# Head attention on one core: the value product of a whole 512-query chunk, two key tiles behind, and a new order of scores and maxima

## The chip, the cores and the metric

The kernel runs on one NeuronCore of a Trainium2 chip. Its engines are TensorE (PE; its weight loads are shown apart as PEld), VectorE (DVE), ScalarE (ACT), GpSimd (POOL) and the queue that issues the DMAs (SP). The metric is the device time of one execution in microseconds (us), lower is better. Times are medians of a few runs of the same program. Most executions agree within 0.3%.

## The reference

Two transformer layers over x of 8 batches, 1024 rows, 128 columns. The part that matters here is the attention of the first layer: 16 heads of width 8, with a running maximum over blocks of 64 keys.

```
Q, K, V = split_heads(x @ q_w.T), split_heads(x @ k_w.T), split_heads(x @ v_w.T)   # 8 x 16 x 1024 x 8
for each block of 64 keys:
    scores = einsum('bhqd,bhkd->bhqk', Q, K_blk) * SCALE
    m_new  = maximum(m, scores.max(-1));   corr = exp(m - m_new)
    p      = exp(scores - m_new)
    l      = p.sum(-1) * corr + p.sum(-1)
    out    = out * corr + p @ V_blk
out = out / l;   x = layernorm(x + out @ out_w.T + out_b)
```

Then come a gated MLP with three matrix stages, a causal attention with one head, and a mixture of 16 small experts, each followed by a layer norm. The change does not touch them.

## The kernel before

**Stages.** `head_attention` does the 16 heads of all 8 batches and takes the first 1476 us of the trace. The rest of the kernel, `mlp_causal_experts`, comes after it.

**Units.** A unit is one chunk of 512 queries (CH) of one group of 4 heads (G). There are 8 units to a batch and 64 in all. A unit has 8 key tiles of 128 keys. This document calls the work of one key tile a step, so a unit is 8 steps and the stage has 512.

**What a step computes.** PE makes four score tiles, one for each head h = 0 to 3 (`score_tile`, L487): 128 keys by 512 queries, one matmul each, with a depth of 34 rows. Heads 0 and 2 sit on the rows from partition 0, heads 1 and 3 on the rows from partition 64 (`head_rows`). ACT takes the exponential of each (L415) and writes it to `prob`, which holds two key tiles. PE multiplies them by the values (`values`, L500): four matmuls, one for each head, each on its own 32 columns of the array, into one accumulator `acc`. They are plain f32 and show in the trace as two weight loads and two matmul records each. In the same step PE makes two max tiles for a later unit (`max_pair`, L477): 128 queries by 512 keys for two heads, one on each half of the rows. DVE reduces each one (L325, L328). Those maxima enter the scores as extra rows of the queries (`q_st`), so that the exponential needs no further input.

**PSUM.** Max tiles have two buffers, `max_ps[0]` and `max_ps[1]`. Max tile s waits in `max_pair` until DVE has reduced tile s-2. Score tiles rotate through `ring`, three banks. The order in which the banks are taken is the list TURNS: four scores for each key tile, and one more turn after key tiles 1, 3 and 6 ("p", a projection piece for the next batch) and after key tile 4 ("n", a transpose of the maxima). The extra turns keep their place in the rotation also in units that do not use them. `wait_bank` waits until the last user of that bank has been read: for a score, until its exponential is done. A turn takes bank number (index modulo 3).

**Order on PE.** It is written out by hand in `batch`: max tile, two scores, max tile, values of the first 256 queries of the key tile one step behind, two scores, values of the last 256 queries of it. At the end of key tile 4 the maxima of the next unit are transposed (`turn_max`, L507), after POOL has split them (L290 to L294). A projection piece (`project`, L460 and L463) comes at the end of its key tile. There are six pieces for each of the 7 batches that follow the first, 42 in all: key tiles 1, 3 and 6 of unit 1, key tile 3 of unit 2, and key tiles 1 and 3 of unit 5 (one unit earlier for the pieces of units 1 and 2 in the first batch).

**The others.** ACT writes key tile t of `prob` only when the values of key tile t-2 are done (`pv_done`). DVE reduces the two max tiles of each step, ends the maxima of a unit (`row_maxima`, L336 and L338) after the last one, which stands in key tile 3, copies `acc` (L345) after the second max tile of the next unit, and once a batch inverts the denominators. PE waits for `max_placed` ahead of each unit.

## Time and profile before

| | us |
|---|---|
| median of three runs | 2565.77 (2564.88 to 2566.11) |
| the profiled execution, its own time | 2563.74 |
| span of its trace | 2562.0 |
| PE busy | 2455.4 (96%) |
| DVE busy | 1764.9 (69%) |
| ACT busy | 1703.8 (67%) |

The mean granted clock of PE is 0.98 of full speed. A matmul's record runs from its start to the modelled end of its result, so that matmuls in a row overlap in the records and a busy PE is not a PE at its peak. What the profile says of order and waits is therefore read from starts. A weight load (PEld) is the first instruction of a matmul and the one that carries its waits. "<-issue" behind an idle time means that the profile shows nothing that was waited for. In the head stage, which is the first 23 of 40 slices of the span, the page shows PE at 9 tenths, DVE at 8 to 9 and ACT at 8.

### The profile page before, as it was taken

To read this page: it belongs to the slowest core of one execution; us is meant where nothing else is said; L and a number is where in the kernel's file an instruction comes from. 1 tells how busy PE (TensorE), PEld (TensorE's weight loads), DVE (VectorE), ACT (ScalarE), POOL (GpSimd) and SP (SyncE) were. 2 spreads that over 40 slices of the span, in tenths; PEclk is the share of its full clock that TensorE was granted. 3 is DMA by queue.
4 is the path that set the end of the run, shared out by engine and by line. 5 is a ranking of instruction groups with operands and counts; after the bars stand their busy time and mean duration, and the time that the engine had idled before them with its cause. 6 is when DMAs were issued, how large, how long until landed. Compare 5 with 4: busy or idle time off the path is not lost. (4 is left out here: it accounts for less than half of the span.)

```text
span 2562.0 us, 43946 instructions
## 1 busy us (share of the span) xinstructions
PE 2455.4 (96%) x16846; PEld 1206.2 (47%) x16846; DVE 1764.9 (69%) x2997; ACT 1703.8 (67%) x3068; POOL 316.5 (12%) x497
## 2 busy tenths in 40 slices
PE   5999999999999999999999999999999999999986
PEld 2444344444443443443444345555565656555565
DVE  5889888888988898898899522444444444444465
ACT  1788888888888888888888834556464645555543
POOL 0100100101101001001000010111112121212121
PEclk6999999999999999999999999999999999999988
DMA  6221211301211212113010110000000000000000
GB/s 171 81 70 42 89 40 33 107 22 49 89 31 42 90 48 91 40 33 105 23 33 16 30 28 26 13 13 13 13 13 21 13 21 13 21 1 9 1 9 25
DMA packets 56848, 104.33 MB, mean 41 GB/s; under 512 B 8464, under 2 KB 33200, under 8 KB 54448
## 3 DMA queue, kind: packets, MB, share of 16 engines
q1 hardware_dynamic: 56640, 101.52, 13.8%
q8 instruction: 134, 2.20, 0.4%
q14 instruction: 74, 0.61, 0.1%
HBM read 56.90 MB, written 43.55 MB: 39 GB/s over the span
## 5 line engine op out<-in xcount | busy, mean ns | idle before, releaser
L415 ACT ACTIVATE prob<-pair 128x512 f32<-128x512 f32 x2048 | 1111.3, 595 | 253.4 <-PE pair L487 228.4
L325 DVE TENSOR_REDUCE blk_max<-pair 128x2 f32<-128x1024 f32 x512 | 626.2, 1223 | 156.2 <-PE pair L477 147.5
L500 PE MATMUL pair<-prob,v_pad 128*32 128x256 f32 x8192 | 655.0, 391 | 6.7 <-ACT prob L415 0.6
L328 DVE TENSOR_REDUCE blk_max<-pair 128x16 f32<-128x1024 f32 x512 | 621.7, 1214 | 0.0
L477 PE MATMUL pair<-k_stack,q_stack 34*128 34x512 f32 x2048 | 531.2, 463 | 24.1 <-DMA q_stack<-z_scr 12.8
L487 PE MATMUL pair<-q_stack,k_stack 34*128 34x512 f32 x2048 | 542.6, 456 | 0.3
L487 PEld LDWEIGHTS pair<-q_stack,k_stack 34*128 34x128 f32 x2048 | 250.8, 184 | 271.4 <-ACT prob L415 217.3
L477 PEld LDWEIGHTS pair<-k_stack,q_stack 34*128 34x128 f32 x2048 | 214.8, 186 | 243.6 <-issue 177.3
L500 PEld LDWEIGHTS pair<-prob,v_pad 128*32 128x32 f32 x8192 | 161.3, 108 | 310.4 <-issue 158.8
L1364 ACT ACTIVATE hid<-pair,w_g 128x512 f32<-128x512 f32 x128 | 88.0, 688 | 275.3 <-PE pair L1534 274.1
L1534 PE MATMUL pair<-gated,w_h 128*128 128x512 f32 x512 | 230.2, 594 | 0.0
L1534 PE MATMUL pair<-hid,w_h 128*128 128x512 f32 x512 | 229.7, 593 | 0.0
L1524 PE MATMUL pair<-x1T,w_w 128*128 128x512 f32 x256 | 127.8, 621 | 20.6 <-ACT silu L1355 14.1
L1534 PEld LDWEIGHTS pair<-hid,w_h 128*128 128x128 f32 x512 | 93.9, 190 | 99.8 <-issue 99.0
L1534 PEld LDWEIGHTS pair<-gated,w_h 128*128 128x128 f32 x512 | 93.2, 190 | 96.9 <-issue 93.4
L290 POOL TENSOR_TENSOR max_parts<-row_max,zeros 128x16 fp32r<-128x16 f32 x64 | 14.2, 222 | 962.4 <-DVE row_max L338 962.4
L1140 DVE SCALAR_TENSOR_TENSOR pre_d<-pair,row_inv,X 128x128 f32<-128x128 f32 x64 | 22.5, 351 | 138.3 <-PE pair L1608 89.8
L1068 DVE SCALAR_TENSOR_TENSOR gated<-pair,w_s,silu 128x512 f32<-128x512 f32 x64 | 47.9, 749 | 98.1 <-PE pair L1524 71.8
L1124 DVE TENSOR_TENSOR pair<-pair,mask 128x128 f32<-128x128 f32 x64 | 19.1, 298 | 133.4 <-PE pair L1572 133.3
L1390 ACT ACTIVATE pT<-pair 128x512 f32<-128x512 f32 (+2 forms) x96 | 43.6, 489 | 77.2 <-PE pair L1581 77.0
L1355 ACT ACTIVATE silu<-pair,w_s 128x512 f32<-128x512 f32 x64 | 44.0, 687 | 62.2 <-PE pair L1524 62.1
L1524 PEld LDWEIGHTS pair<-x1T,w_w 128*128 128x128 f32 x256 | 41.6, 191 | 91.3 <-ACT silu L1355 46.0
(188 smaller groups left out, 2310.7 us busy)
## 6 DMA issues: line engine op xcount, KB each, us to landing
q_stack<-q_scr SPq DMA_DIRECT2D x64, 256.0 KB
k_stack<-k_scr SPq DMA_DIRECT2D x64, 256.0 KB
q_scr<-X SPq DMA_DIRECT2D x7, 2048.0 KB, 6.9
k_scr<-X SPq DMA_DIRECT2D x14, 1024.0 KB, 10.3
X<-in_xT SPq DMA_DIRECT2D x8, 512.0 KB, 5.0
q_stack<-maxT SPq DMA_DIRECT2D x256, 4.0 KB
o_scr<-oT SPq DMA_DIRECT2D x256, 16.0 KB
inv<-r_scr SPq DMA_DIRECT2D x16, 256.0 KB, 3.3
```

Source lines behind the costliest of these rows:

```text
L325: dve.tensor_reduce(blk_max[:, u % 2, heads, q, 0], max_ps[half][:, :].rearrange("p (e k) -> p e k", e=2), AX_X, ALU.max).then_inc(max_tak ...
L328: dve.tensor_reduce(blk_max[:, u % 2, heads, q, 1:NBLK], max_ps[half][:, :].rearrange("p (e n k) -> p e n k", e=2, k=KBLK), AX_X, ALU.max) ...
L415: act.activation(prob[:, tile % 2, h, :], ring[bank_of(("s", tile * G + h))][:, :], ACT.Exp, scale=SCALE0).then_inc(exp_done, 1)
L477: mm = pe.matmul(max_ps[half][:, e * CH:(e + 1) * CH], q_st[g][rows, pair, q0:q0 + P], k_st[g][rows, pair, half * CH:(half + 1) * CH], sta ...
L487: pe.matmul(ring[bank_of(turn)][:, :], k_st[g][rows, h // 2, tile * P:(tile + 1) * P], q_st[g][rows, h // 2, part * CH:(part + 1) * CH], s ...
L500: mm = pe.matmul(acc[32 * h:32 * h + 32, cols], v_pad[g % 2][:, tile, h, :], prob[:, tile % 2, h, cols], start=(tile == 0 and half == 0), ...
L1068: dve.scalar_tensor_tensor(gated[:, n, :], banks.bank(name), scales["s2"][:, n:n + 1], silu[:, n % 2, :], ALU.mult, ALU.mult).then_inc(ban ...
L1355: act.activation(silu[:, n % 2, :], banks.bank(name), ACT.Silu, scale=scales["s1"][:, n:n + 1]).then_inc(banks.release(name), 1)
L1364: act.activation(dst[:, m, :], banks.bank(name), ACT.Gelu, scale=scale[:, m:m + 1]).then_inc(banks.release(name), 1)
L1390: act.activation(pT[i % 2][:, p * QT:p * QT + n, :].rearrange("p a b -> p (a b)"), banks.bank(name)[:, 0:n * P], ACT.Copy).then_inc(banks. ...
L1524: pe.matmul(banks.take(pe, name), w[:, n * P:(n + 1) * P], x1T[:, :], start=True, stop=True).then_inc(banks.full(name), 1)
L1534: mm = pe.matmul(bank, w[:, i, m * P:(m + 1) * P], src[:, i, :], start=(i == 0), stop=(i == MC - 1))
```

## The change

- `values` works on all 512 queries of a key tile in one block of four matmuls, where it had two blocks of 256 queries.
- The block is that of the key tile two steps behind, and stands at the start of the step. It was one step behind, in two places.
- The rest of the step is now two scores, max tile, one score, max tile, one score. The second max tile takes its two heads in the order 1, 0.
- The last two key tiles are multiplied behind the loop. `prob` keeps its two buffers, and the waits of ACT on `pv_done` stay as they are.

```diff
-            def values(b, unit, u, tile, half):
+            def values(b, unit, u, tile):
...
                 for h in range(G):
-                    mm = pe.matmul(acc[32 * h:32 * h + 32, cols], v_pad[g % 2][:, tile, h, :], prob[:, tile % 2, h, cols],
-                                   start=(tile == 0 and half == 0), stop=(tile == NT - 1 and half == 1), skip_group_check=True)
+                    mm = pe.matmul(acc[32 * h:32 * h + 32, :], v_pad[g % 2][:, tile, h, :], prob[:, tile % 2, h, :],
+                                   start=(tile == 0), stop=(tile == NT - 1), skip_group_check=True)
...
-                        ahead_max(0)
+                        if tile >= 2:
+                            values(b, unit, u, tile - 2)
+                        elif not (first and u == 0):
+                            values(b, unit - 1, u - 1, NT + tile - 2)
                         score_tile(b, u, tile, 0, last)
                         score_tile(b, u, tile, 1, last)
-                        ahead_max(1)
-                        values_before(0)
+                        ahead_max(0, (0, 1))
                         score_tile(b, u, tile, 2, last)
+                        ahead_max(1, (1, 0))
                         score_tile(b, u, tile, 3, last)
-                        values_before(1)
                         if tile == 4 and not (last and u == UNITS - 1):
                             wait_bank(("n", 0), b, u, last)
                             turn_max(unit + 1)
...
-            for half in range(2):
-                values(B - 1, B * UNITS - 1, UNITS - 1, NT - 1, half)
+            for tile in range(NT - 2, NT):
+                values(B - 1, B * UNITS - 1, UNITS - 1, tile)
```

The instructions of PE in one plain step of the kernel before, from one first max tile to the next. L477 is a max tile, L487 a score, L500 the values; `pair` is PSUM, and `exp_done` and `max_taken` are the counts of ACT and DVE:

```order
L477 MATMUL pair<-k_stack,q_stack 128x512 [waits max_taken]
L477 MATMUL pair<-k_stack,q_stack 128x512
L487 MATMUL pair<-q_stack,k_stack 128x512 [waits exp_done] x2
L477 MATMUL pair<-k_stack,q_stack 128x512 [waits max_taken]
L477 MATMUL pair<-k_stack,q_stack 128x512
L500 MATMUL pair<-prob,v_pad 32x256 [waits exp_done]
L500 MATMUL pair<-prob,v_pad 32x256 x3
L487 MATMUL pair<-q_stack,k_stack 128x512 [waits exp_done] x2
L500 MATMUL pair<-prob,v_pad 32x256 [waits exp_done]
L500 MATMUL pair<-prob,v_pad 32x256 x3
```

The same step of the changed kernel, where the values stand at L499:

```order
L499 MATMUL pair<-prob,v_pad 32x512 [waits exp_done]
L499 MATMUL pair<-prob,v_pad 32x512 x3
L487 MATMUL pair<-q_stack,k_stack 128x512 [waits exp_done] x2
L477 MATMUL pair<-k_stack,q_stack 128x512 [waits max_taken]
L477 MATMUL pair<-k_stack,q_stack 128x512
L487 MATMUL pair<-q_stack,k_stack 128x512 [waits exp_done]
L477 MATMUL pair<-k_stack,q_stack 128x512 [waits max_taken]
L477 MATMUL pair<-k_stack,q_stack 128x512
L487 MATMUL pair<-q_stack,k_stack 128x512 [waits exp_done]
```

The second block of values is gone, and all four scores now stand between two blocks of values. The fourth score stands last, directly ahead of the next values.

The end of key tile 4 and the start of key tile 5 in the kernel before, on PE, with the transpose of the maxima (L507):

```order
L487 MATMUL pair<-q_stack,k_stack 128x512 [waits exp_done] x2
L500 MATMUL pair<-prob,v_pad 32x256 [waits exp_done]
L500 MATMUL pair<-prob,v_pad 32x256 x3
L507 MATMUL pair<-ident,max_parts 48x128 [waits max_split,exp_done]
L477 MATMUL pair<-k_stack,q_stack 128x512 [waits max_taken]
```

The same place in the changed kernel, where the transpose is L505:

```order
L477 MATMUL pair<-k_stack,q_stack 128x512 [waits max_taken]
L477 MATMUL pair<-k_stack,q_stack 128x512
L487 MATMUL pair<-q_stack,k_stack 128x512 [waits exp_done]
L505 MATMUL pair<-ident,max_parts 48x128 [waits max_split,exp_done]
L499 MATMUL pair<-prob,v_pad 32x512 [waits exp_done]
L499 MATMUL pair<-prob,v_pad 32x512 x3
```

The transpose stood between values and a max tile and now stands between the fourth score and the values. The projection pieces move in the same way.

## Rows read from the trace of the kernel before

**Rows 1.** The page's costliest group: busy us, mean ns | idle before, releaser.

```profile
L415 ACT ACTIVATE prob<-pair 128x512 f32<-128x512 f32 x2048 | 1111.3, 595 | 253.4 <-PE pair L487 228.4
```

**Rows 2.** Waits from 100 to 1400 us: total, times, longest.

```profile
PEld pair L487 <- ACT prob L415: 197.9, 528, 0.4
```

**Rows 3.** Timeline of two steps and the next one's copy: start, length, what.

```profile
608.26 0.50 PE L477 MATMUL pair<-k_stack,q_stack 34*128 34x512 f32 x2
608.60 0.39 PE L487 MATMUL pair<-q_stack,k_stack 34*128 34x512 f32 x2
...
609.15 0.64 PE L500 MATMUL pair<-prob,v_pad 128*32 128x256 f32 x8
...
609.72 0.51 PE L487 MATMUL pair<-q_stack,k_stack 34*128 34x512 f32 x2
...
610.73 0.49 PE L477 MATMUL pair<-k_stack,q_stack 34*128 34x512 f32 x2
...
611.39 0.18 PEld L487 LDWEIGHTS pair<-q_stack,k_stack 34*128 34x128 f32 x1 [0.30 <-ACT prob L415]
...
613.62 0.51 PE L477 MATMUL pair<-k_stack,q_stack 34*128 34x512 f32 x2
...
616.44 0.68 DVE L345 COPY oT<-pair 128x512 f32<-128x512 f32 x1
```

**Rows 4.** Timeline of weight loads, the transposes of four units in a row.

```profile
583.74 0.10 PEld L507 LDWEIGHTS pair<-ident,max_parts 128*48 128x48 f32 x1 [0.41 <-issue]
...
605.38 0.10 PEld L507 LDWEIGHTS pair<-ident,max_parts 128*48 128x48 f32 x1 [0.41 <-issue]
...
628.27 0.10 PEld L507 LDWEIGHTS pair<-ident,max_parts 128*48 128x48 f32 x1 [0.41 <-issue]
...
651.91 0.10 PEld L507 LDWEIGHTS pair<-ident,max_parts 128*48 128x48 f32 x1 [0.41 <-issue]
```

**Rows 5.** Timeline in the last unit, where no max tiles are made.

```profile
1469.63 0.66 PE L727 MATMUL pair<-ident,x 128*128 128x128 f32 x4
...
1470.22 0.50 PE L487 MATMUL pair<-q_stack,k_stack 34*128 34x512 f32 x2
...
1470.82 2.06 ACT L415 ACTIVATE prob<-pair 128x512 f32<-128x512 f32 x4 [0.57 <-PE pair L487]
...
1472.93 0.18 PEld L487 LDWEIGHTS pair<-q_stack,k_stack 34*128 34x128 f32 x1 [0.29 <-ACT prob L415]
...
1473.36 0.16 PEld L500 LDWEIGHTS pair<-prob,v_pad 128*32 128x32 f32 x8 [0.25 <-issue]
```

**Rows 6.** Timeline in the MLP, f32 matmuls of 512 columns in a row.

```profile
1489.83 0.19 PEld L1534 LDWEIGHTS pair<-gated,w_h 128*128 128x128 f32 x1 [0.24 <-issue]
1490.26 0.19 PEld L1534 LDWEIGHTS pair<-gated,w_h 128*128 128x128 f32 x1 [0.24 <-issue]
```

**Rows 7.** Timeline of DVE around the end of a unit's maxima.

```profile
601.68 1.22 DVE L328 TENSOR_REDUCE blk_max<-pair 128x16 f32<-128x1024 f32 x1
...
603.43 1.22 DVE L325 TENSOR_REDUCE blk_max<-pair 128x2 f32<-128x1024 f32 x1
604.56 1.22 DVE L328 TENSOR_REDUCE blk_max<-pair 128x16 f32<-128x1024 f32 x1
```

**Rows 8.** Timeline of POOL at the same place, the last part of the split.

```profile
604.01 0.22 POOL L294 TENSOR_TENSOR max_parts<-row_max,max_parts 128x16 f32<-128x16 f32 x1
```

**Rows 9.** Timeline of PE around a projection piece.

```profile
618.75 1.12 PE L460 MATMUL pair<-X,w_q 128*128 128x512 f32 x2
619.80 0.51 PE L477 MATMUL pair<-k_stack,q_stack 34*128 34x512 f32 x2
```

**Rows 10.** Weight loads of all transposes (ns, then first and last start).

```profile
L507 PEld LDWEIGHTS pair<-ident,max_parts x64: 101/102/116, 46.2 to 1446.7; 128*48 128x48 f32 x64
```

**Rows 11.** Timeline at the end of the stage, the last values.

```profile
1475.60 1.07 PE L500 MATMUL pair<-prob,v_pad 128*32 128x256 f32 x16 [0.60 <-ACT prob L415]
```

More of the change, by code:

```diff
@@ L465, in project, with max_pair @@
                 mm.then_inc(projected, 1)
-            def max_pair(n, unit, u, s):
+            def max_pair(n, unit, u, s, order=(0, 1)):
                 g, part = u % UNITS // 2, u % 2
@@ L474, in max_pair @@
                 q0 = part * CH + q * P
-                for e in range(2):
+                for e in order:
                     rows = head_rows(2 * pair + e)
@@ L488, in score_tile @@
                           q_st[g][rows, h // 2, part * CH:(part + 1) * CH], start=True, stop=True).then_inc(scored, 1)
[L490 removed]
+            def values(b, unit, u, tile):
                 g = u % UNITS // 2
[L493 to L494 removed]
+                if tile == 0:
                     wait(pe, acc_copied, unit)
```

14 lines of the change are left out of this document (3 added, 11 removed).

## The prediction, made before the changed kernel had run

> **What bounds the kernel now.** I read the page first: ACT spends 1111.3 us on the exponentials of the head stage, and sits idle ahead of them for 228.4 us until a score comes [rows 1]. Then the waits of the stage: PE's scores wait for an exponential 528 times, 197.9 us in all [rows 2]. So PE, which looks full, stands still for a part of the time. The step by step timeline shows where. The first step runs from 608.26 to 610.73, 2.47 us. The second runs to 613.62, 2.89 us, and in it the load of the second score waits until 611.39 for ACT [rows 3]. The reader is to see that the two steps have the same work. They differ by the turns of the three-bank ring. Where TURNS has an extra turn ahead of a key tile (tiles 2, 5 and 7), the second score takes the bank of the last score of the step before and must wait for the newest exponential. Elsewhere it takes an older one.
>
> The transposes give the length of a unit: 605.38 - 583.74 = 21.64 us for one with no projection piece [rows 4]. All 64 lie between 46.2 and 1446.7 [rows 10].
>
> **The price of PE's blocks, from starts.** A max tile, two scores and a max tile: 609.15 - 608.26 = 0.89. A block of values of 256 queries: 609.72 - 609.15 = 0.57 [rows 3]. A single score that waited, up to the values behind it: 1473.36 - 1472.93 = 0.43 [rows 5]. The second half of the scores costs about as much as a block of its own, 0.43 or 0.44. Sum: 0.89 + 0.57 + 0.44 + 0.57 = 2.47, the undisturbed step. One more of the same kind between two others on the same rows costs 0.23 (two lie in the 0.89, behind a first one of 0.34 [rows 3] and ahead of an end of 0.32).
>
> **The change, part by part.** *Values in one block.* The trace has no value matmul of 512 columns. Two f32 passes of 256 columns now fit in 0.57, and one pass of 512 columns takes 1490.26 - 1489.83 = 0.43 [rows 6], so each of the two passes grows by half of that, 0.215. The block takes 0.57 + 0.43 = 1.00, where two blocks took 1.14. The lower bound is two passes with nothing around them, 0.86. The upper one is 1.14, no gain at all. I take 1.00, the nearest rows put together. By itself this is 0.14 us a step, and PE changes four times between 34-row and 32-column work before and twice after.
>
> *The four scores between two value blocks.* PE alone would need 0.89 + 0.23 = 1.12 for two max tiles and four scores in a row, and 1.12 + 1.00 = 2.12 for the step. But score 3 takes the bank of score 0 of the same key tile, three turns back, in each step, as no extra turn stands inside a tile. Before, a max tile and a value block stood between the first two scores and the last two, and hid that wait. Now it is a ring: score 0 can start only behind the values, score 3 waits for score 0's exponential, and the next values wait behind score 3 in PE's order. Its length:
> - start of score 0 to start of its exponential, 1470.82 - 1470.22 = 0.60 [rows 5];
> - the exponential, 0.595 [rows 1];
> - its end to the load that waits for it: four from 1470.82 end at 1472.88, PE goes on at 1472.93, 0.05 [rows 5];
> - score 3 to the values, 0.43;
> - values to the next score 0, 1.00.
>
> That is 2.67 us (0.595 taken for the first term too, 0.60 being rounded). ACT has nothing else to do when score 0 comes: its fourth exponential begins at about 2.08 of the step and ends at 2.67, ahead of the next score 0's result. So 8 steps take 21.36, where the old unit took 21.64 with its transpose and with its three long steps. The extra turns cost nothing any more: the second score waits to 0.05 at most.
>
> *DVE.* Two reductions take 1.13 each in a row (604.56 - 603.43) [rows 7]: 2.27 of 2.67. The first begins at 0.34 + 0.39 + 0.05 = 0.78 of the step, the second at 1.92. The second max tile may be issued at 0.94 before it delays score 3, and it is free at 0.58. The end of the unit's maxima adds 1.75 - 1.13 = 0.62 [rows 7] and the copy of `acc` about as much [rows 3], so both fit. `pv_done` of a unit's last key tile comes a step later, but DVE reaches the copy later still, at 0.39 of key tile 1, so the copy doesn't wait. The order 1, 0 in the second max tile puts score 3 behind head 1 and score 2 beside it. It costs nothing and saves nothing, as score 3 waits anyhow.
>
> *The transpose.* From the start of the last reduction to the end of the split: 604.01 + 0.22 - 601.68 = 2.55, and 0.05 to PE [rows 7, 8]. In key tile 3 it starts at 1.92, so PE can transpose at 4.52. It gets there at 2.67 + 1.67 = 4.34 (score 3 at 1.24, then 0.43). That is a wait of 0.18, where before there was none, and the transpose itself, 0.22 as before (it ran ahead of a max tile, and I take the same ahead of values). Unit: 21.36 + 0.40 = 21.76, against 21.64. That is +0.12 times 64 units, +8, less 0.12 in the three units of each batch that have a piece at key tile 3 and reach the transpose late, -3: **+5 us**.
>
> *The projection pieces.* One takes 619.80 - 618.75 = 1.05 [rows 9]. It now stands inside the ring, between score 3 and the values, and its own bank comes free 0.06 after PE gets there: 1.11. Before, it filled the time that the long steps lost anyway. The unit with two pieces takes 628.27 - 605.38 = 22.89, 1.25 over a plain one, 0.63 for each piece; the next has two pieces and the denominators' inverse on DVE, and takes 651.91 - 628.27 = 23.64, so that the inverse costs 0.75 [rows 4]. 42 pieces times (1.11 - 0.63): **+20 us**. I leave the inverse at its 0.75.
>
> *Start and end.* The first two steps have no values. The last 11 steps, behind the last transpose, make no max tiles and ran faster than the others. They took 1475.60 - 1446.67 = 28.9 to the last values [rows 10, 11], with two blocks of the MLP in them, one of 1470.22 - 1469.63 = 0.59 [rows 5] and one that I estimate at 1.05 like a piece. The ring doesn't ask for max tiles and stays at 2.67: 0.22 + 1.00 + 10 x 2.67 + 2.72 + 1.64 = 32.3, and the last block is 0.14 shorter. **+3 us**.
>
> Sum: 5 + 20 + 3 = +28 on the execution's own 2563.7, 2592. The median of the runs is 2 us above that execution: **2594 us**, 1.1% slower.
>
> The Trainium skill ("Perfetto Trace Analysis", Identifying the Most-Contended Engine) says that a gap which repeats on the engine that should be full can mean too few buffers in PSUM for the next tile. Rows 2 agree with it, and it speaks against this change: the work is denser, and the ring still has three banks.
>
> **The rivals.**
> *DVE or PE becomes the bound, and the kernel gets faster.* If the ring were not closed (the exponential reaching score 3 in time), the step would be the larger of PE's 2.12 and DVE's 2.27. DVE needs 16 x 1.13 + 0.62 + 0.68 = 19.4 a unit, 2.2 less than now, times 63: -139, 2427 us. For it: ACT has 25% to spare. Against: score 3's wait is in the code, and score 0 to score 3 is 1.24 by rows while PE brings only 0.79 of work between them. It decides from the point where the exponential comes 0.45 us sooner. The Trainium skill ("TensorEngine Tiling (Array Packing)", Key Properties) says that a change of tiling mode, not of tile, drains the array. By that rule alone, two drains fewer would bring the step to this rival's price.
> *The two cancel.* If the ring is 0.04 us shorter and the pieces hide half of what I charge, the time stays at 2561 to 2571.
> *The long value block brings nothing.* At 1.14 the ring is 2.81, 0.14 times 512 more: 2665 us. Against: passes of 512 columns run at 0.43 in the MLP, with no loss.
>
> **How the numbers follow.** The forecast has 0.75, with a range of its own of 2578 to 2610 (0.03 us of the ring is 15 us). The faster rival has 0.09, cancelling 0.09, the dear value block 0.07. To leave out no more than 2 in 10 the range takes in the cancelling case and a part of the upper side: 2564 to 2620. This kernel's measurements can tell 0.2%, 5 us, from no change. Faster 0.09; same 0.10, with a little of the forecast's lower end; slower 0.81.
>
> **What would show it.** In a plain step the start of values to the start of values is 2.67 in every step, not 2.47 and 2.9 by turns. Score 3's load waits for ACT about 0.45 us in each of 512 steps, and the waits of L487 for ACT rise above 200 us. Values to score 0 is 1.00. The transpose waits for POOL about 0.2. A step with a piece takes 3.8. The stage ends at about 1503. Wrong would be: a step under 2.6, score 3 waiting for nothing, or DVE without gaps.

## The result and the profile after

The changed kernel takes 2642.3 us in the median of four executions, 3.0% more than the 2565.3 of the kernel before. The four lie far apart: 2606.0, 2636.8, 2647.8 and 2658.8, where the kernel before stays within 2559 to 2566. The ratio is 1.022, with a 95% interval of 1.015 to 1.029; it is taken over the two executions that count as undisturbed, 2606.0 and 2636.8, but as the disturbance is a part of this result, I give the single times where they matter. The forecast was 2594 us with a range of 2564 to 2620. The direction was right, the size was not, and the median lies outside the range. Only the lowest of the four lies inside it.

The page of the changed kernel, from its execution of 2647.8 us (span 2646.0). First the granted clock of TensorE in 40 slices of the span, then costly groups, in the columns of [rows 1]:

```profile
PEclk6999999999999997599999869999999999999988
...
L415 ACT ACTIVATE prob<-pair 128x512 f32<-128x512 f32 x2048 | 1058.7, 603 | 397.3 <-PE pair L487 397.2
...
L487 PEld LDWEIGHTS pair<-q_stack,k_stack 34*128 34x128 f32 x2048 | 300.3, 191 | 712.6 <-ACT prob L415 604.8
...
L499 PE MATMUL pair<-prob,v_pad 128*32 128x512 f32 x4096 | 576.6, 637 | 0.0
```

ACT now waits 397 us for scores, where it waited 228 [rows 1]. The weight loads of the scores sit idle 605 us until an exponential ends. The clock falls twice, around the 16th slice and at the end of the head stage. In the kernel before it was 9 tenths or more from the second slice to the 38th.

A plain step of the changed kernel (start, length, what):

```profile
607.86 0.54 PE L487 MATMUL pair<-q_stack,k_stack 34*128 34x512 f32 x2
...
608.44 0.39 PE L487 MATMUL pair<-q_stack,k_stack 34*128 34x512 f32 x1
608.46 2.06 ACT L415 ACTIVATE prob<-pair 128x512 f32<-128x512 f32 x4 [0.61 <-PE pair L487]
...
609.11 0.18 PEld L487 LDWEIGHTS pair<-q_stack,k_stack 34*128 34x128 f32 x1 [0.35 <-ACT prob L415]
...
609.54 0.16 PEld L499 LDWEIGHTS pair<-prob,v_pad 128*32 128x32 f32 x8 [0.25 <-ACT prob L415]
609.54 1.07 PE L499 MATMUL pair<-prob,v_pad 128*32 128x512 f32 x8
...
610.53 0.18 PEld L487 LDWEIGHTS pair<-q_stack,k_stack 34*128 34x128 f32 x2 [0.84 <-ACT prob L415]
```

Read it as the ring of the prediction. Score 0 starts at 607.86 and its exponential at 608.46, 0.60 later. Score 3's load goes at 609.11, 0.65 after that: the exponential and 0.05. The values follow at 609.54, 0.43 later. They end at 610.53, 0.99 later, with the next score 0. The sum is 2.67. Every plain step at full clock has it; the short and long steps of [rows 3] are gone. The idle time ahead of score 3's load is 0.35 in this step and 0.48 or 0.49 in most of the others.

Now the same steps at the low clock, some 430 us later:

```profile
1041.58 1.94 PE L499 MATMUL pair<-prob,v_pad 128*32 128x512 f32 x8
...
1045.71 1.93 PE L499 MATMUL pair<-prob,v_pad 128*32 128x512 f32 x8
```

They are 4.13 us long. The stretches of that execution, with the granted clock in the third column from the right:

```profile
960.00:1024.00 64.00, 62.10 (x358) 24.32 (x354) 55.64 (x54) 47.78 (x94) 6.86 (x10) 0.98 0.20 49
1022.00:1120.00 98.00, 98.00 (x376) 39.06 (x374) 57.26 (x55) 48.42 (x95) 6.71 (x12) 0.50 0.17 58
1122.00:1140.00 18.00, 17.72 (x110) 7.51 (x114) 15.17 (x16) 13.67 (x28) 0.58 (x3) 1.00 0.26 62
1508.00:1530.00 22.00, 20.40 (x68) 6.50 (x60) 1.29 (x2) 10.38 (x20) 0.38 (x1) 0.50 0.03 6
```

The low level is 1.2 GHz, half of 2.4. The fall in the middle begins just before 1022 and ends just after 1120, 99 us later. What stands ahead of it, on DVE and on PE:

```profile
1019.63 0.95 DVE L618 RECIPROCAL sums<-sums 128x128 f32<-128x128 f32 x1
...
1021.72 0.19 PEld L477 LDWEIGHTS pair<-k_stack,q_stack 34*128 34x128 f32 x2 [0.87 <-DVE blk_max L328]
```

L618 is the inverse of the denominators, which DVE makes once a batch. The second max tile of that step waits for DVE behind it, and the clock falls within a third of a microsecond of that wait's end. The section on what stays open comes back to this place.

The transposes of all units (ns, first and last start), to be set beside [rows 10]:

```profile
L505 PEld LDWEIGHTS pair<-ident,max_parts x64: 101/102/116, 46.8 to 1507.1; 128*48 128x48 f32 x64
```

From the first transpose to the last it is 1460.3 us, where it was 1400.5: +59.8 us. The rest of the added 84 us of span, 24.2 us, lies behind the last transpose.

### The profile page after: what moved, and what is told of

The parts are those of the page before. It is cut to its first block and busy times, and to the rows that moved or that the text cites. A ratio compares the mean times of both kernels' runs of the same rounds, so it can differ in the third digit from the quotient of the medians.

```text
span 2646.0 us, 35753 instructions
## 1 busy us (share of the span) xinstructions
PE 2509.9 (95%) x12750; PEld 1206.2 (46%) x12750; DVE 1770.4 (67%) x2997; ACT 1649.5 (62%) x3068; POOL 315.2 (12%) x497
## 5 line engine op out<-in xcount | busy, mean ns | idle before, releaser
L415 ACT ACTIVATE prob<-pair 128x512 f32<-128x512 f32 x2048 | 1058.7, 603 | 397.3 <-PE pair L487 397.2
L487 PE MATMUL pair<-q_stack,k_stack 34*128 34x512 f32 x2048 | 738.9, 489 | 27.6 <-ACT prob L415 5.7
L487 PEld LDWEIGHTS pair<-q_stack,k_stack 34*128 34x128 f32 x2048 | 300.3, 191 | 712.6 <-ACT prob L415 604.8
L499 PE MATMUL pair<-prob,v_pad 128*32 128x512 f32 x4096 | 576.6, 637 | 0.0
L477 PE MATMUL pair<-k_stack,q_stack 34*128 34x512 f32 x2048 | 464.0, 424 | 24.8 <-DMA q_stack<-z_scr 12.3
L477 PEld LDWEIGHTS pair<-k_stack,q_stack 34*128 34x128 f32 x2048 | 246.2, 194 | 59.1 <-DVE blk_max L328 26.2
L1518 PE MATMUL pair<-x1T,w_w 128*128 128x512 f32 x256 | 128.7, 625 | 20.6 <-ACT silu L1349 14.1
L499 PEld LDWEIGHTS pair<-prob,v_pad 128*32 128x32 f32 x4096 | 82.3, 110 | 137.4 <-ACT prob L415 65.2
```

The costliest lines, as they stand in the source:

```text
L415: act.activation(prob[:, tile % 2, h, :], ring[bank_of(("s", tile * G + h))][:, :], ACT.Exp, scale=SCALE0).then_inc(exp_done, 1)
L477: mm = pe.matmul(max_ps[half][:, e * CH:(e + 1) * CH], q_st[g][rows, pair, q0:q0 + P], k_st[g][rows, pair, half * CH:(half + 1) * CH], sta ...
L487: pe.matmul(ring[bank_of(turn)][:, :], k_st[g][rows, h // 2, tile * P:(tile + 1) * P], q_st[g][rows, h // 2, part * CH:(part + 1) * CH], s ...
L499: mm = pe.matmul(acc[32 * h:32 * h + 32, :], v_pad[g % 2][:, tile, h, :], prob[:, tile % 2, h, :], start=(tile == 0), stop=(tile == NT - 1 ...
L1518: pe.matmul(banks.take(pe, name), w[:, n * P:(n + 1) * P], x1T[:, :], start=True, stop=True).then_inc(banks.full(name), 1)
```

## The experiments

In the diffs, `+` and `-` are against the kernel that is named.

### The changed kernel again (measured twice)

No edit.

> The changed kernel once more, as it is. Its first trace shows every step at 2.66 to 2.67 us where TensorE's granted clock is 1.00, and 4.13 us in a stretch of 99 us where it is 0.5 to 0.6; the clock of its four runs lies between 0.948 and 0.977, and the time falls as it rises. Theory 1 (ring and clock): the ring of score 0, its exponential, score 3 and the values costs some 28 us and is there in each run, and what is above 2592 is clock: each run lands on one line through (0.948, 2659) and (0.977, 2606), so 1.8 us for each 0.001 of clock. Theory 2 (the clock was an accident of those runs): this time the clock is 0.983 as in the kernel before, and all runs are at 2590 to 2597.

> The changed kernel again in five rounds, beside the next run on the same chip. Of its eight executions so far three are at 2604 to 2606 and five at 2637 to 2659. If its clock falls by chance of the execution, a part of these six is again above 2630.

Measured: 2605.2, 2603.8, 2646.5 and 2658.8, then 2603.2, 2646.5, 2613.1, 2604.3, 2608.1 and 2658.7. Of all 14 executions of this program seven are above 2630 and seven between 2603 and 2613, on each of two chips and beside a kernel before that never left 2559 to 2567. The clock's fall is no accident of one session. It comes and goes with the execution. The time falls as the mean granted clock rises, as the first theory has it: 0.948 goes with 2659 us, 0.954 with 2647, 0.972 with 2613 and 0.978 with 2603 to 2604. No execution came to 2590 to 2597, as the second theory wanted.

The trace of the execution of 2605.2 had no fall in the middle. Its transposes:

```profile
L505 PEld LDWEIGHTS pair<-ident,max_parts x64: 101/102/114, 46.8 to 1470.7; 128*48 128x48 f32 x64
```

and its stretches, the head stage and the last unit:

```profile
60.00:1460.00 1400.00, 1362.60 (x8159) 546.42 (x8161) 1228.05 (x1188) 1056.48 (x2090) 117.15 (x244) 1.00 0.19 55
1472.00:1500.00 28.00, 25.38 (x96) 7.97 (x92) 5.04 (x17) 14.07 (x28) 1.22 (x2) 0.59 0.02 4
```

Without the fall, the first to the last transpose takes 1423.9 us, +23.4 on the kernel before. My terms for that stretch were +5 and +20. The fall in the other execution made the same stretch 36 us longer. By its steps I get the same: 99 us at 4.13 instead of 2.67 us lose 99 x (1 - 2.67 / 4.13) = 35.

But behind the last transpose this execution still has 2603.4 - 1470.7 = 1132.7 us, where the kernel before has 1115.3. That is +17.4, and I had forecast +3. The clock of 0.59 stands right there, in the steps without max tiles. The last block of values starts 41.0 us behind the last transpose, where it was 28.9 [rows 10, 11]. So 12.1 of the 17.4 lie in the 11 steps, and the other 5.3 behind them, where the clock is still low at first (0.66 from 1506 to 1530).

### The wait filled with duplicates

Against the changed kernel. It only adds work: each step computes score 2 twice and head 1 of the second max tile twice.

```diff
-                for e in order:
+                for e in ((1, 1, 0) if order == (1, 0) else order):
...
-                pe.matmul(ring[bank_of(turn)][:, :], k_st[g][rows, h // 2, tile * P:(tile + 1) * P],
+                for _ in range(2 if h == 2 else 1):
+                    mm = pe.matmul(ring[bank_of(turn)][:, :], k_st[g][rows, h // 2, tile * P:(tile + 1) * P],
...
+                mm.then_inc(scored, 1)
```

> The changed kernel with two matmuls more in each step, in the time in which score 3 waits: score 2 is computed twice into the same bank, and head 1 of the second max tile twice. The results are the same, it is only more work. Theory 1 (the clock falls because TensorE stands still some 0.45 us in each step): the step stays at 2.67, since both fit ahead of 1.24 us, where score 3's exponential comes, the clock stays at 1.00 through the head stage, and the time is 2590 to 2597 in every run, less than the changed kernel's with more work. Theory 2 (the clock falls for another cause, such as the long value blocks, or by chance): stretches of low clock as before, 2606 to 2659. Theory 3 (the duplicates do not fit): the step grows to 2.75 to 2.9, 2635 to 2710 with no low clock.

Measured: 2608.5 us in the median (2605.1, 2609.2, 2607.9, 2613.0). The step:

```profile
605.93 0.19 PEld L488 LDWEIGHTS pair<-q_stack,k_stack 34*128 34x128 f32 x2 [0.84 <-ACT prob L415]
...
607.17 0.18 PEld L488 LDWEIGHTS pair<-q_stack,k_stack 34*128 34x128 f32 x1 [0.25 <-ACT prob L415]
...
608.60 0.19 PEld L488 LDWEIGHTS pair<-q_stack,k_stack 34*128 34x128 f32 x2 [0.84 <-ACT prob L415]
```

Still 2.67, with score 3 at 1.24. So there was room for two more matmuls in a plain step, and that shows that TensorE itself doesn't set its length. Over the whole stage they are not quite free: from the first transpose to the last (47.1 to 1476.3) it takes 1429.2 us, 5.3 more than without them. The highest of the four executions is 2613.0. It missed the 2590 to 2597 that I had expected, since the low clock behind the last transpose was there all the same (0.61 from 1480 to 1500).

Nor is the clock at 1.00 throughout the stage. It falls once in this trace, again right behind the inverse on DVE, and is back within 4 us:

```profile
477.27 0.95 DVE L620 RECIPROCAL sums<-sums 128x128 f32<-128x128 f32 x1
...
478.00:480.00 2.00, 1.51 (x10) 0.85 (x6) 2.00 (x3) 1.58 (x3) 0.00 (x0) 1.00 0.00 0
481.00:484.00 3.00, 3.00 (x11) 0.64 (x12) 1.03 (x3) 0.60 (x1) 1.69 (x4) 0.50 0.00 0
485.00:495.00 10.00, 10.00 (x69) 4.46 (x68) 8.75 (x8) 7.85 (x17) 2.20 (x1) 1.00 0.40 161
```

### The value block in two halves, in one place (measured twice)

Against the changed kernel.

```diff
-                for h in range(G):
-                    mm = pe.matmul(acc[32 * h:32 * h + 32, :], v_pad[g % 2][:, tile, h, :], prob[:, tile % 2, h, :],
+                for half in range(2):
+                    cols = slice(half * (CH // 2), (half + 1) * (CH // 2))
+                    for h in range(G):
+                        mm = pe.matmul(acc[32 * h:32 * h + 32, cols], v_pad[g % 2][:, tile, h, :], prob[:, tile % 2, h, cols],
...
```

> The changed kernel with its value block cut back into two blocks of 256 queries, one right behind the other in the same place. The ring theory says that the value block is part of the ring with its whole length: it grows from 1.00 to about 1.11 to 1.14 us (no change of tiling between the halves, so the end of 0.11 may be paid once: then 1.02 to 1.05), and the step from 2.67 by the same amount, to 2.69 at the least and 2.81 at the most: +10 to +72 us on the changed kernel. The rival (the values are hidden and score 3's wait sets the step whatever the values take): the step stays at 2.67.

> The kernel with the value block in two halves, one behind the other, in five rounds. Its step was 2.67 as that of the changed kernel, so nothing is lost by the halves, and its four executions lay at 2607 to 2615, none high. If matmuls of 512 columns in the value block are what lets the clock fall in the middle of the stage, none of these six is above 2630. If its low times were luck, about half are.

Measured: 2608.7 us (2606.7, 2606.8, 2614.9, 2610.7), and the second time 2607.8 (four executions, 2606.2 to 2614.9). The block, from its start to the next score 0:

```profile
604.72 1.07 PE L501 MATMUL pair<-prob,v_pad 128*32 128x256 f32 x16
605.72 0.50 PE L487 MATMUL pair<-q_stack,k_stack 34*128 34x512 f32 x2
```

It takes 1.00, as long as the block of 512, where the expectation was 1.02 to 1.14. The step stays at 2.67, as the rival had it, and over the stage the two traces with halves are 2 to 3 us longer. So the 0.14 us between two blocks of 0.57 and one of 1.00 are not the price of shorter matmuls. They are paid where the blocks stand apart, with work of another tiling between them. The Trainium skill ("TensorEngine Tiling (Array Packing)", Key Properties) says that switching the tiling mode drains the array. The trace agrees, with 0.14 for the one pair of switches more; no run took the switches away by themselves. But that doesn't speak for the rival, in which the length of the block doesn't matter, as the block has kept its length.

None of these eight executions was above 2615, and the two traces show no fall in the middle. By themselves they would have said that 512 columns are its cause. Two of the later experiments, the heads in the other order and the old order at the end, have the same halves and show the fall, so that reading is wrong.

### The heads of the second max tile in the other order

Against the kernel with the halves.

```diff
-                        ahead_max(1, (1, 0))
+                        ahead_max(1, (0, 1))
```

> The changed kernel with its value block in two halves in one place, and the second max tile's heads in the order 0, 1. By the ring theory score 3 waits for its exponential until 1.24 us whichever head comes last: the step stays at 2.67 and the time at 2606 to 2615. If the order 1, 0 was needed, so that score 3 follows a matmul on its own rows early, the step grows by up to 0.1 us, +50 us.

Measured: 2644.1, 2604.3, 2662.5 and 2643.8. Score 0, score 3 and the values of a step:

```profile
603.16 0.50 PE L487 MATMUL pair<-q_stack,k_stack 34*128 34x512 f32 x2
...
604.40 0.49 PE L487 MATMUL pair<-q_stack,k_stack 34*128 34x512 f32 x1
604.83 1.07 PE L501 MATMUL pair<-prob,v_pad 128*32 128x256 f32 x16
605.83 0.50 PE L487 MATMUL pair<-q_stack,k_stack 34*128 34x512 f32 x2
```

The step is 2.67 and score 3 is at 1.24, as expected. The order of the heads does nothing. The profiled one, 2644.1, has the fall of the clock, at 0.53 from 675 to 765 us; the other two high ones have a mean clock as low as its own (0.947 and 0.957, against its 0.958), and the one at 2604.3 has 0.978.

### A shorter exponential

Against the changed kernel. Head 0's exponential covers 256 of its 512 queries, except in the first two key tiles of all; the other probabilities of that head are left as they were.

```diff
+                            n = CH // 2 if h == 0 and not (first and u == 0 and tile < 2) else CH
-                            act.activation(prob[:, tile % 2, h, :], ring[bank_of(("s", tile * G + h))][:, :], ACT.Exp,
+                            act.activation(prob[:, tile % 2, h, 0:n], ring[bank_of(("s", tile * G + h))][:, 0:n], ACT.Exp,
```

> The changed kernel with the exponential of head 0 over 256 of its 512 queries, the rest of that head's probabilities being left as they were (a part of the work is left out). The ring theory: an exponential of 256 columns takes about 0.595 - 0.21 = 0.38 us, and as it stands in the ring the whole step gets shorter by the same 0.21, to 2.45, a unit from 21.80 to 20.1 or somewhat more, as the transpose then waits longer: -85 to -110 us, 2500 to 2520. The rival (another wait sets the step, such as VectorE's two reductions at 2.27 plus latency or the values): the step stays over 2.6 and the time over 2580. It also tells of the clock: with a fuller TensorE it should stay up.

Measured: 2537.4 us (2530.8, 2537.9, 2537.0 and one of 2573.6 with the fall). Two starts of the scores, with score 3 between them:

```profile
657.42 0.50 PE L488 MATMUL pair<-q_stack,k_stack 34*128 34x512 f32 x2
...
658.45 0.18 PEld L488 LDWEIGHTS pair<-q_stack,k_stack 34*128 34x128 f32 x1 [0.27 <-ACT prob L416]
...
659.88 0.19 PEld L488 LDWEIGHTS pair<-q_stack,k_stack 34*128 34x128 f32 x2 [0.84 <-ACT prob L416]
```

Score 3 comes at 1.03 instead of 1.24 and the step is 2.46 instead of 2.67. One exponential of four, shorter by 0.21, made the whole step 0.21 shorter. That is the ring. The time fell less than I expected (2500 to 2520). One reason is that the transpose doesn't get faster with it: it now waits 0.64 us for POOL's split. Another is the low clock: three of the four have a mean clock of 0.974 to 0.977, and the traced one falls four times, each time behind the inverse, three times for less than 4 us and once for over 90.

```profile
656.23 0.27 PE L506 MATMUL pair<-ident,max_parts 128*48 128x128 f32 x1 [0.64 <-POOL max_parts L294]
```

### One part of the change alone: one block of values, one step behind

Against the kernel before.

```diff
-            def values(b, unit, u, tile, half):
+            def values(b, unit, u, tile):
...
-                    mm = pe.matmul(acc[32 * h:32 * h + 32, cols], v_pad[g % 2][:, tile, h, :], prob[:, tile % 2, h, cols],
+                    mm = pe.matmul(acc[32 * h:32 * h + 32, :], v_pad[g % 2][:, tile, h, :], prob[:, tile % 2, h, :],
...
                         values_before(0)
                         score_tile(b, u, tile, 2, last)
                         score_tile(b, u, tile, 3, last)
-                        values_before(1)
```

> The kernel before with one part of the change alone: the values of all 512 queries in one block, one step behind, behind the second max tile. It asks whether the ring (four scores, three banks and one value block a step) is what costs, wherever the block stands. Scores 2 and 3 then stand right behind the values, score 1 of the next step takes the bank of score 2 and waits until 0.53 + 0.60 + 0.05 = 1.18, the second max tile and the values come behind it: 1.18 + 0.66 + 1.00 = 2.84 us in a step, and in three steps of a unit, where an extra turn makes score 1 wait for score 3, 1.72 + 0.66 + 1.00 = 3.38. A unit is then 24.3 us against 21.64, +2.7 times 63: 2735 us, 2690 to 2760. The rival (the loss comes of being two steps behind, and one block is a gain by itself): a unit under 21.6 and a time of 2500 to 2565.

Measured: 2741.8 us (2737.8 to 2744.2), ratio 1.069 (1.067 to 1.070). Four starts of the values, two plain steps and one behind an extra turn:

```profile
601.12 1.06 PE L499 MATMUL pair<-prob,v_pad 128*32 128x512 f32 x8
...
603.96 1.07 PE L499 MATMUL pair<-prob,v_pad 128*32 128x512 f32 x8
...
606.80 1.06 PE L499 MATMUL pair<-prob,v_pad 128*32 128x512 f32 x8
...
610.12 1.07 PE L499 MATMUL pair<-prob,v_pad 128*32 128x512 f32 x8
```

2.84, 2.84 and 3.32, against the forecast 2.84 and 3.38. So one block of values a step costs 177 us in the old order. The two steps behind and the new order of the scores together win most of it back, but not all; no run has one of them without the other. As long as there are three banks, four scores and only one block of values between them, a score waits for an exponential of its own turn.

### More filling at the end

Against the kernel with the duplicates: three more pairs of matmuls in each of the 11 last steps, ahead of score 3.

```diff
+                        if last and (u == UNITS - 1 or (u == UNITS - 2 and tile >= 5)):
+                            pe.wait_ge(max_taken, B * UNITS * TILES)
+                            for _ in range(3):
+                                for e in (1, 0):
+                                    rows = head_rows(e)
+                                    pe.matmul(max_ps[1][:, e * CH:(e + 1) * CH], q_st[u // 2][rows, 0, (u % 2) * CH:(u % 2) * CH + P],
+                                              k_st[u // 2][rows, 0, 0:CH], start=True, stop=True)
```

> The changed kernel with the duplicates of the filled one (score 2 twice, head 1 of the second max tile twice), and in the 11 last steps, which make no max tiles, three more pairs of 34-row matmuls between score 2 and score 3 into a PSUM tile that nobody reads. In the changed kernel's repeat those steps ran at 4.13 us with a granted clock of 0.51, right behind the last max tile, and some 40 us of low clock lie there that the kernel before has not. Theory (TensorE's clock falls where the ring leaves too little matmul work in a step): with the gaps filled the tail's steps stay at 2.67 and clock 1.00, and the time is 2590 to 2596, 12 to 15 us under the filled kernel's 2608, with more matmuls. Rival (the clock falls there because of the change of stage, whatever PE does): 2603 to 2613 as before.

Measured: 2599.6 us (2613.4, 2599.7, 2599.6, 2598.8). The trace is that of the 2613.4, the worst of the four, and its clock did fall behind the last transpose: its steps take 4.72 us there, being too full for 1.2 GHz. The other three are 8 us or so under the kernel with the duplicates alone. There is no trace of them, but their mean granted clock is on record, and it is 0.982, where the traced one has 0.976 and the kernel with the duplicates alone 0.974 to 0.978. So in three of four executions less clock was lost, which speaks for the theory, and in the fourth the filling did not help. Where in the kernel it was won is not shown, and the time stayed above the 2590 to 2596 that the theory gave.

### The old order at the end

Against the kernel with the halves: from key tile 5 of the last unit but one, the values stand one step behind, in two places, as in the kernel before.

```diff
+            LATE = (B * UNITS - 2) * NT + 5
...
+                        late = unit * NT + tile >= LATE
...
+                        def values_before(half):
+                            if late and tile > 0:
+                                values(b, unit, u, tile - 1, (half,))
+                            elif late:
+                                values(b, unit - 1, u - 1, NT - 1, (half,))
...
                         score_tile(b, u, tile, 1, last)
+                        values_before(0)
                         ahead_max(0, (0, 1))
...
                         score_tile(b, u, tile, 3, last)
+                        values_before(1)
```

> The changed kernel with its value block in two halves in one place (eight executions of it so far at 2606 to 2615), and with the old order, values one step behind in two places, from key tile 5 of the last unit but one on, where no max tiles are made. If the 13 to 20 us above 2592 in those executions are low clock, and it falls because the ring leaves TensorE too little to do in these 11 steps, the clock now stays up over the end of the stage as in the kernel before (which had 3.4 us of low clock there), and the time is 2587 to 2594. If the clock falls there whatever the order is, by something that the ring did earlier, it stays at 2603 to 2612. Filling those steps with duplicates did not keep the clock up, which speaks for the second.

> The same kernel without the duplicates, in the same call, on the same chip, five rounds: its four executions so far were at 2627, 2627, 2628 and 2647, all with the clock's fall in the middle. If the duplicates matter, some or all of these six are above 2615 and the others at 2588 to 2595. If it is the chip or the hour, they look like the filled kernel's.

The second of these texts belongs to a second session, in which the kernel ran beside that of the next experiment.

Measured: 2626.7, 2646.6, 2626.8 and 2627.7, and in the second session 2627.7, 2603.7, 2627.3, 2606.9, 2591.2 and 2646.3. The first trace, a stretch in the middle and one at the end of the stage:

```profile
675.00:765.00 90.00, 89.90 (x542) 45.16 (x542) 54.54 (x53) 46.04 (x90) 2.06 (x8) 0.54 0.15 50
1510.00:1535.00 25.00, 24.68 (x212) 9.94 (x212) 5.04 (x17) 20.68 (x40) 1.22 (x2) 1.00 0.03 6
```

and its transposes:

```profile
L511 PEld LDWEIGHTS pair<-ident,max_parts x64: 101/102/117, 46.6 to 1508.7; 128*48 128x48 f32 x64
```

At the end of the stage the clock is 1.00 now, and behind the last transpose lie 2624.9 - 1508.7 = 1116.2 us, 0.9 more than in the kernel before. So the low clock there hangs on the order of the last 11 steps. It is not the change of stage. All sixteen traces agree: in the six whose last steps have two blocks of values apart (the kernel before, the two with another rotation, this one twice and the next) the clock is 1.00 in the 28 us behind the last transpose, and in the ten with one block in one place it falls to 1.2 GHz there. In this kernel the fall in the middle is there and costs its 35 us: 2626.7 - 35 = 2592. The execution of 2591.2 was not traced, but its mean granted clock is 0.984, that of the kernel before (0.983), so it had neither fall. The forecast for the changed kernel's own execution was 2592. The executions of 2603.7 and 2606.9 have 0.977 and 0.975 and no trace; where they lost their 13 and 16 us is not shown.

### Both

Against the kernel with the old order at the end: the duplicates in all steps ahead of it.

> The changed kernel with its value block in two halves, the old order in the last 11 steps, and the duplicates (score 2 twice, head 1 of the second max tile twice) in all other steps. So far: with the old order at the end the clock stays up there; of the ring kernels without duplicates (the changed one, the one with halves, the one with heads in order 0, 1, the one with the old order at the end) 14 of 30 executions were above 2615, and each trace of one shows 99 us of clock 0.5 in the middle of the stage; of the two with duplicates none of 8. If a TensorE that waits 0.45 us in a step is what lets the clock fall there, all six executions of this one are at 2588 to 2595, where the prediction had the changed kernel. If the 8 were luck, about half of these are at 2620 to 2650.

Measured: 2595.7 us in the median of four (2590.8, 2595.4, 2596.0, 2596.9), ratio 1.011 (1.010 to 1.013). The three highest are just above the 2588 to 2595 that I had expected. It ran in the same session and on the same chip as the six executions above, 2591 to 2646. Its head stage:

```profile
60.00:1450.00 1390.00, 1378.76 (x12950) 778.57 (x12949) 1214.34 (x1175) 1044.03 (x2066) 116.70 (x241) 1.00 0.19 55
```

With two matmuls more in nearly every step the kernel is 21 us faster in the median. Over all kernels with the ring at 2.67 us: with the duplicates none of 12 executions was above 2615, without them 17 of 36. This is weaker than it looks. The 17 are not spread evenly: the kernel with the halves has none in eight without any duplicates, and its median of 2608 is that of the changed kernel with duplicates. And the 1.00 of the line above is rounded. This trace too has a fall behind an inverse, at 845 us, that lasts less than 4 us.

### The kernel before, with a rotation that only real turns move

Against the kernel before. A list of all turns of all units, in order, gives the bank; the place of a projection piece in a unit without one is no longer in it.

```diff
-        def bank_of(turn):
-            return TURNS.index(turn) % len(ring)
+        RUN, USED = [], {}
+        for rb in range(B):
+            for ru in range(UNITS):
+                for rt in range(NT):
+                    RUN += [("s", rb, ru, rt * G + h) for h in range(G)]
+                    if rt == 4 and not (rb == B - 1 and ru == UNITS - 1):
+                        RUN.append(("n", rb, ru, 0))
+                    if rt in PIECE_TILES and rb < B - 1 and piece_of(rb, ru, PIECE_TILES.index(rt)) is not None:
+                        RUN.append(("p", rb, ru, PIECE_TILES.index(rt)))
+        for k, turn in enumerate(RUN):
+            USED[turn] = k
+        def bank_of(turn, b, u):
+            return USED[(turn[0], b, u, turn[1])] % len(ring)
...
```

`wait_bank` goes by the same list.

> The kernel before, with its own order, where a bank of the ring is taken only by turns that exist: the places of projection pieces in units that have none no longer move the rotation. It tests how I read the long steps of the kernel before (2.89 us, where the second score waits for the newest exponential, because an extra turn stands ahead of the key tile). If that is so, 150 of the 192 long steps behind a piece's place (those with no piece) fall from 2.90 to 2.47: -66 us, 2500 us, and only the step behind the transpose keeps its wait. The rival: VectorE (19.4 us of a unit of then 20.3) or the copy of acc takes over, and the gain is half of that or less, 2530 to 2565.

Measured: 2515.1 us (2509.3 to 2515.2), ratio 0.980 (0.978 to 0.981). Two transposes in a row:

```profile
565.65 0.10 PEld L512 LDWEIGHTS pair<-ident,max_parts 128*48 128x48 f32 x1 [0.41 <-issue]
586.26 0.10 PEld L512 LDWEIGHTS pair<-ident,max_parts 128*48 128x48 f32 x1 [0.41 <-issue]
```

A plain unit takes 20.61 us instead of 21.64. That confirms my reading of the long steps [rows 3], and it is the kernel that beats both: 50 us, with the old order of the instructions and another rule for three banks. It is less than the 66 us that I had expected and more than the rival's half of that. What took the rest I didn't follow up.

### The same, with the transpose in the middle of key tile 5

Against the kernel just above.

```diff
...
                         values_before(0)
+                        if tile == 5 and not (last and u == UNITS - 1):
+                            wait_bank(("n", 0), b, u, last)
+                            turn_max(unit + 1)
                         score_tile(b, u, tile, 2, last)
                         score_tile(b, u, tile, 3, last)
                         values_before(1)
-                        if tile == 4 and not (last and u == UNITS - 1):
-                            wait_bank(("n", 0), b, u, last)
-                            turn_max(unit + 1)
...
```

> The kernel before with the rotation that only existing turns move (2515 us), and the transpose of the maxima moved from the end of key tile 4 to the middle of key tile 5, between the first values and score 2, its copy on ScalarE behind the exponential of score 1. The second score of key tile 5 then no longer takes the bank of the newest score: its wait of about 0.23 us goes in each of 63 units, -10 to -15 us: 2500 to 2505. If score 3 or the copy waits instead, no gain: 2512 to 2520.

Measured: 2526.2 us (2521.5 to 2527.0), 11 us slower than without the move, where I had expected 10 to 15 faster. The waits of the max tiles for DVE and of DVE for max tiles, with the move:

```profile
PEld pair L483 <- DVE blk_max L341: 78.9, 167, 1.0
DVE blk_max L338 <- PE pair L483: 78.5, 135, 1.2
```

and without it:

```profile
DVE blk_max L337 <- PE pair L482: 70.0, 155, 1.2
PEld pair L482 <- DVE blk_max L340: 35.8, 71, 1.0
```

The max tiles now wait 79 us for DVE where they waited 36. DVE needs some 19.4 us of a unit of 20.6, and TensorE, not being held at the transpose any more, runs into it at other places. I didn't follow it to the single step.

## Why the prediction was right and where it was wrong

**The ring: right.** 2.67 us was forecast, and 2.66 to 2.68 is in every plain step at full clock, with each of its links at its forecast length. The duplicates (a plain step no longer) and the shorter exponential (0.21 for 0.21) show that it is the bound. What the prediction takes from the Trainium skill, that a gap which repeats can mean too few buffers, stands in "Perfetto Trace Analysis" under Optimization Strategy. The trace agrees: score 3 waits for one of three banks in every plain step, with its load idle for 0.35 to 0.49 us.

**The value block: right in size, wrong in its reason.** I took 1.00 for 512 columns and measured 0.99 to 1.00. I had put the gain down to the one block of 512; two adjacent blocks of 256 take the same. The prediction also says that two drains fewer would bring the step to the price of the faster rival. They are worth 0.14, so 2.47 would become 2.33, not the rival's 2.27.

**DVE and the copy: right.** The exponential of score 0 sets score 3 in all plain steps that I read, also behind the copy and the end of the maxima. The one exception is the step with the inverse, once a batch, where a max tile waits for DVE. **The order 1, 0: right**, it does nothing.

**The transpose: a little short.** A plain unit was forecast at 21.76 and came at 21.81:

```profile
571.49 0.10 PEld L505 LDWEIGHTS pair<-ident,max_parts 128*48 128x48 f32 x1 [0.49 <-ACT prob L415]
...
593.30 0.10 PEld L505 LDWEIGHTS pair<-ident,max_parts 128*48 128x48 f32 x1 [0.48 <-ACT prob L415]
```

The transpose waits for POOL's split as forecast (about 0.2 us, in 43 of 64 units). The step with it takes 3.14, where 2.67 + 0.40 = 3.07 was forecast.

**The pieces: right.** A step with one takes 3.78, as forecast. Both terms together were +25 from the first to the last transpose, and +23.4 was measured in the trace without a fall in the middle.

**The end of the stage: the term that was mis-sized.** "+3 us" was worked out at full clock. It measured 17.4 us, since the clock falls to 1.2 GHz when the max tiles are over and is still low in the first steps of the next stage. In those 11 steps the changed kernel gives TensorE four scores and one value block in 2.67 us. The kernel before did the same work in about 2.5 us a step ((28.9 - 1.6) / 11 [rows 10, 11]), and there the clock was 1.00. With the old order in those 11 steps the excess is 0.9 us.

**The step that failed: the clock was taken to be the same.** The sum went by the rows of the kernel before at full clock, "2.67 in every step", and had no term for a TensorE that is granted less. In about half of the executions the clock falls to 1.2 GHz in the middle of the stage, for 99 us in the traces that show it, and costs 35 us. That and the 14 us at the end take 2592 to 2606 and 2641. The times above 2641 are not all traced. The one of 2647.8 that is has 24.2 us more than the kernel before behind the last transpose instead of 17.4. Of the rivals, none had it: all three were about waits and blocks. The range failed with it. Its upper end of 2620 was held up by a dearer value block, and not by anything that varies from one execution to the next. Seven of the 14 executions lie inside it. That so many do is luck in part, since the 14 us at the end of the stage, which no term had, happen to fit in.

**What stays open.** Why the clock falls in the middle in one execution and not in the next. But it falls at one place only. The traces of the kernels with the ring have 13 falls between 65 and 1435 us: four of 99 us, one of 92, and eight of less than 4. Each of the 13 begins 2.3 to 4.0 us after the start of the denominators' inverse on DVE, which comes once in some 180 us. In that step the second max tile waits for DVE: its load is idle for 0.9 to 1.2 us, the longest such wait in the stage. In the kernel before, a max tile's load is idle for 0.82 us there and nothing fell.

The wait alone isn't the answer. The traces of the changed kernel and of the halves without a fall have the same 0.9 to 1.2 us in every batch. The two kernels with the old order and another rotation have 1.02 to 1.04 us, and no fall in their traces. The kernel with only the merged values waits more in each plain step but has no such wait at the inverse; it held its clock until the last transpose in its trace (1.00 from 60 to 1600 us), with all four times within 7 us.

Nor did the duplicates keep the clock from falling. All five falls in their three traces are short, and of the eight falls in the other traces five are long; the three short ones are in the kernel with the shorter exponential. Whether the fuller steps are what lets the clock come back sooner is not shown. No run took the inverse out of that step, which is the test that is missing.

## What to carry to other kernels

With n banks in rotation, look for n + 1 producers in a row between two long blocks of other work: the last one waits for the first one's consumer, and everything behind it in the queue waits too. Merging blocks saved 0.14 us a step here and opened a wait of some 0.45 us, which the second block had covered. Before a change is worked out, see whether turns that are not taken move the rotation; that alone was worth 2%. And when a change leaves TensorE with regular gaps, forecast a second time with parts of the stage at 1.2 GHz, measure more than a few executions, and look for what stands ahead of each fall of the clock.

## What the runs showed of the hardware

- The same program ran at 2603 or at 2659 us on one core, with a mean granted TensorE clock of 0.978 or 0.948. A step of 2.67 us became 4.13 where the clock was 1.2 instead of 2.4 GHz.
- The clock fell in the middle of a stage in which PE looks full, 13 times in eight traces, and each time in the one step of a batch in which PE waits about 1 us for DVE. It stayed low for 92 or 99 us or for less than 4.
- More work can be faster: with duplicates in the gaps the median fell from 2617.1 (six executions) to 2595.7 us (four) in one session. Between two other kernels, with and without duplicates, there was no difference (2608.5 and 2608.7).
- Two adjacent value blocks of 256 columns take as long as one of 512, 1.00 us; apart they take 1.14.
